# Cross-attention in a decoder layer: the two score pairs of a step are issued with the max products between them instead of the values product

## The chip, the cores and the metric

The kernel runs on one core of one Trainium2 chip. A core has five engines with instruction streams of their own: PE (TensorE, matrix products), DVE (VectorE), ACT (ScalarE), POOL (GpSimd) and SP (SyncE, here an issuer of DMAs). Each engine works through its stream in order, and the engines wait for one another on semaphores. The metric is device microseconds (us) of one launch. Before the change it is 1530.64 us, the median of three runs from 1525.64 to 1531.44.

## The reference, cut to what matters

One decoder layer on 8 sequences of 256 tokens with 512 features: gated linear attention, then cross-attention, then a mixture of 16 experts of which 4 are taken per token; a residual and a layernorm follow each. The change is in the cross-attention only, which in the reference is:

```python
q = jnp.einsum('oc,bct->bot', Wq, target) + bq[None, :, None]     # SIZE = 256 channels, 16 heads of 16
k = jnp.einsum('oc,bcs->bos', Wk, source) + bk[None, :, None]
v = jnp.einsum('oc,bcs->bos', Wv, source) + bv[None, :, None]
dot = jnp.einsum('bhdt,bhds->bhts', q, k) / math.sqrt(HEAD_DIM)    # T = S = 512
mask = target_mask[:, :, :, None] * source_mask[:, :, None, :]
dot = mask * dot - (1.0 - mask) * NEG
amap = jax.nn.softmax(dot, axis=-1) * mask
out = jnp.einsum('bhts,bhds->bhdt', amap, v)
```

## The kernel before, in words

**Tiling.** The cross-attention is a loop of N = 128 steps (lines 1560 to 1591 on PE, written out in full, not a hardware loop). A step n belongs to batch b = n // 16 and is step s = n % 16 of it. A batch has four groups of four heads; a group has four steps, one for each block of 128 source positions. A step computes, for four heads, the scores of 128 source positions against 512 targets, their exponentials, and adds the product with the values to the group's output.

**What PE issues for a step.**

- `scores(n, 0)` and `scores(n, 1)` (line 1316): two pairs of matmuls, one matmul per head, each into a whole PSUM bank of 128x512. A pair is issued only when the banks of both its matmuls are free: `bank` is called for the first and for the second ahead of the two matmuls (lines 1312 and 1313).
- `values(n - 2)` (line 1333): the products of the exponentials of two steps ago with the values, added up in the one PSUM bank `table` over the four steps of a group. It is the last to count up `pv_made`, by one for each step.
- `scores_max(n + 8, 0)` and `scores_max(n + 8, 1)` (line 1301): the scores of a later step in the other orientation, into two PSUM buffers `ps_a` of two banks each. DVE reduces each buffer to its row maxima (line 952), and PE may fill a buffer again when DVE has read it (`a_kept`, line 1298).
- in every step with s % 4 == 1, `turn_max` (line 1322): the maxima of the next group are transposed on PE.
- in most steps a projection or another small product: a piece of the next batches' queries, keys or values (lines 1269 and 1284), a transpose of finished tokens (line 1358), or router logits (line 1368). It is called the step's piece below.

**What ACT does for a step** (lines 881 to 909): two exponentials for the first score pair (line 750), two for the second, and the copy of the piece out of PSUM. In a step with s % 4 == 1, from n = 5 on, two more copies stand between the two pairs of exponentials: `keep_o` (line 758), which takes the finished output of a group out of `table`, and `keep_max` (line 733), which takes the transposed maxima. These 31 steps are called turn steps below, and one exponential is written exp(n, 0) to exp(n, 3).

**What sets the order.** The scores, the turned maxima and the pieces share a ring of three PSUM banks. `uses_of_ring` (line 271) lists all uses in one order, ACT empties them in this order, each copy counts `b_kept` up by one, and a use waits until the use three places ahead of it has been emptied:

```python
order += [("exp", n, 0), ("exp", n, 1)]
if n % NC == 1 and n // NC + 1 < NG * B:
    order.append(("max", n // NC + 1))
order += [("exp", n, 2), ("exp", n, 3)] + behind(n)      # behind(n): the step's piece
```

In the last eight steps, which have no max products, the ring has a fourth bank (line 296). The copy of a group's output waits for the last of that group's four values products:

```python
def keep_o(G):                                            # called in step n with G = n // 4 - 1
    act.wait_ge(pv_made, NC * G + NC)                     # NC = 4
```

With n = 4q + 1 this count is 4q, which is reached when `values(4q - 1)`, that is `values(n - 2)`, has ended: the one that PE issues in the same step. Three more streams touch this loop: ACT issues the load of the copied maxima into the score operands (`load_max`, line 742), SP moves the copied group output to where it is normalised (`move_heads`, lines 380 and 383), and DVE has, apart from the maxima, a reciprocal, layernorm moments and in the last two batches router work.

Of the kernel before, what the change touches and what calls it, by code (L numbers as in the profile page):

```python
# [15 lines left out]
B, L, D = 8, 256, 512  # L16
# [68 lines left out]
def attention(nc, A, S, x, R, V, stage, ident, table, consts2_loaded, in_loaded):  # L85
# [5 lines left out]
    NC, NG = T // P, 4  # L91
    STEPS = NG * NC
    N = B * STEPS
    LEAD = 2 * NC
# [9 lines left out]
    with ExitStack() as ctx:  # L104
# [198 lines left out]
        def half_of(b, o):  # L303
            return (2 * b + o) % SLOTS, (2 * b + o) // SLOTS
# [924 lines left out]
        def _(pe):  # L1229
            def bank(*use):  # L1230

                at = USE[use]
                if at < 2:
                    pe.wait_ge(q_kept, KC * LAST + at + 1)
                elif at < EARLY:
                    pe.wait_ge(b_kept, at - 1)
                elif at < WIDER + RING:
                    pe.wait_ge(b_kept, max(EARLY, at - RING + 1))
                elif at < WIDER + len(late_ring):
                    pe.wait_ge(a_kept[0], N)  # L1240
                else:
                    pe.wait_ge(b_kept, at - len(late_ring) + 1)
                if at in (4, 5):
                    pe.wait_ge((k_kept, v_kept)[at - 4], NT)
                if at == EARLY + RING - 1:
                    pe.wait_ge(t_lo, NT)
                return ring_bank(at)

            def project_qk(b, i, h):
                qk, o = i % 2, i // 2  # L1250
                if qk and b == 1 and o == 0 and h == 0:
                    pe.wait_ge(ctx_loaded[1], 16)
                if not qk and b < 2 and o == 0 and h == 0:
                    pe.wait_ge(y_stats, 3 * (2 * b + 2))
                if b >= 2 and o == 0 and not qk and h == 0:
                    pe.wait_ge(cut_step, CUT["x", b])
                if b >= 2 and o == 0 and qk:
                    pe.wait_ge(cut_step, CUT["ctx", b, h])
                out = bank("qk", b, i, h)
                cols = slice(h * C, (h + 1) * C)  # L1260
                if b < 2:
                    for c in range(2):
                        rhs = ctx_in[b % 2][:, c, cols] if qk else x[:, 2 * b + c, cols]
                        mm = nc.tensor.matmul(out[:, 0:C], w_qk[:, qk, c, o], rhs, start=(c == 0), stop=(c == 1))
                else:
                    passes = [(c, wi, xi) for wi, xi in SPLITS for c in range(2)]
                    for n, (c, wi, xi) in enumerate(passes):
                        rhs = (ctx_cut if qk else x_cut)[xi][:, c, cols]
                        mm = nc.tensor.matmul(out[:, 0:C], w_qk_cut[wi][:, qk, c, o], rhs, start=(n == 0), stop=(n == 5))
                mm.then_inc(b_made, 1)  # L1270
# [17 lines left out]
            def scores_max(k, i):  # L1288

                b, g, c = k // STEPS, k % STEPS // NC, k % NC  # L1290
                slot, turn = half_of(b, g // 2)
                p = 2 * (g % 2) + i
                if g % 2 == 0 and c == 0 and i == 0:
                    pe.wait_ge(rows_loaded[slot], 64 * (turn + 1))
                    for qk in range(2):
                        pe.wait_ge(stack_loaded[slot][qk], 16 * 6 * (turn + 1))
                if k > 0:
                    pe.wait_ge(a_kept[i], k)
                for e in range(2):
                    rows = slice(64 * e, 64 * e + ROWS_A)  # L1300
                    mm = nc.tensor.matmul(ps_a[i][:, e], q_stack[rows, slot, p, c * P:(c + 1) * P],  # L1301
                                          k_stack[rows, slot, p, :], start=True, stop=True)
                mm.then_inc(a_made[i], 1)

            def scores(n, i):

                b, g, c = n // STEPS, n % STEPS // NC, n % NC
                slot, _ = half_of(b, g // 2)
                p = 2 * (g % 2) + i
                if c == 0 and i == 0:  # L1310
                    pe.wait_ge(max_loaded[g % 2], 32 * (n // NC // 2 + 1))
                first = bank("exp", n, 2 * i)
                second = bank("exp", n, 2 * i + 1)
                for e, out in enumerate((first, second)):
                    rows = slice(64 * e, 64 * e + ROWS_B)
                    nc.tensor.matmul(out[:], k_stack[rows, slot, p, c * P:(c + 1) * P], q_stack[rows, slot, p, :],  # L1316
                                     start=True, stop=True).then_inc(b_made, 1)

            def turn_max(G):
                pe.wait_ge(max_step, 2 * G + 2)  # L1320
                out = bank("max", G)
                nc.tensor.transpose(out[0:32, 0:P], max_parts[:, G % 2].bitcast(F32), ident[:]).then_inc(b_made, 1)

            def values(n):

                b, g, c = n // STEPS, n % STEPS // NC, n % NC
                pe.wait_ge(b_kept, USE["exp", n, 3] + 1)
                if g == 0:
                    pe.wait_ge(v_filled, NC * b + c + 1)
                if c == 0 and n > 0:  # L1330
                    pe.wait_ge(o_kept, n // NC)
                for h in range(4):
                    mm = nc.tensor.matmul(ps_pv[32 * h:32 * h + 32, :], v_aug[:, b % 2, c, 4 * g + h, :],  # L1333
                                          probs[:, n % 3, h], start=(c == 0), stop=(c == NC - 1))
                mm.then_inc(pv_made, 1)
# [25 lines left out]
            def logits(b, tiles=(0, 1)):  # L1361
                if b == 0:
                    pe.wait_ge(R["loaded"], 80)
                out = bank("logits", b)
                for i in tiles:
                    pe.wait_ge(b_kept, USE["turn", 2 * b + i] + 1)
                    for c in range(KC):
                        mm = nc.tensor.matmul(out[:, i * E_:(i + 1) * E_], xT_r[:, i, c], R["w"][:, c, :],
                                              start=(c == 0), stop=(c == KC - 1))
                if 1 in tiles:  # L1370
                    mm.then_inc(b_made, 1)
# [188 lines left out]
            for n in range(N):  # L1560
                b, s = n // STEPS, n % STEPS
                scores(n, 0)
                if n >= 2:
                    values(n - 2)
                if s % NC == 1 and n // NC + 1 < NG * B:
                    turn_max(n // NC + 1)
                scores(n, 1)
                if n + LEAD < N:
                    scores_max(n + LEAD, 0)
                    scores_max(n + LEAD, 1)  # L1570
                if s == 0 and b >= 3:
                    logits(b - 3)
                if s in (2, 3, 4, 5) and b + 1 < B:
                    project_qk(b + 1, 2 + (s - 2) // 2, s % 2)
                if s in (6, 7, 10, 11) and b + 1 < B:
                    project_v(b + 1, (6, 7, 10, 11).index(s))
                if s in (8, 9) and 2 <= b < B - 1:
                    turn_x2(2 * (b - 2) + s - 8)
                if s in (4, 5) and b == B - 1:
                    turn_x2(2 * b - 4 + (4, 5).index(s))  # L1580
                if s == 13 and b == B - 1:
                    turn_x2(NT - 4)
                    turn_x2(NT - 3)
                if s in (6, 14) and b == B - 1:
                    logits(b - 2 if s == 6 else b - 1)
                if s in (1, 7, 14) and b == B - 1:
                    rank_tokens(nc, pe, R, K, (1, 7, 14).index(s), bank("rank", (1, 7, 14).index(s))).then_inc(b_made, 1)
                if s in (8, 10, 14) and b == B - 1:
                    spread_heads(NG * b + (8, 10, 14).index(s))
                if s >= 12 and b + 2 < B:  # L1590
                    project_qk(b + 2, (s - 12) // 2, s % 2)
# [1033 lines left out]
```

## Time and profile before

| what | value |
|---|---|
| median of three runs | 1530.64 us |
| the profiled execution | 1530.45 us |
| its span, first to last instruction | 1528.8 us |
| PE busy over the span | 1418.1 us (93%) |
| DVE busy | 952.5 us (62%) |
| ACT busy | 728.9 us (48%) |
| POOL busy | 864.1 us (57%) |
| cross-attention loop in the trace | about 309 to 757 us |

The trace numbers its times in microseconds from the first instruction. Each row of the timeline is a run of equal instructions: its start, how long the run lasts, the engine, the line of the kernel, the operation, what it writes and reads, how many instructions are in the run, and in brackets the time the engine was idle ahead of it and whom it waited for. A matmul's duration is its own latency; the next one starts earlier than it ends.

### The profile page before, as it was taken

How to read it: one execution, taken by the hardware profiler on the slowest of the kernel's cores; microseconds unless marked ns; L12 is line 12 of the kernel's file. 1: busy time of each engine (PE TensorE's matmuls, PEld its weight loads, DVE VectorE, ACT ScalarE, POOL GpSimd, SP SyncE). 2: the span in 40 equal slices, each digit the busy share in tenths (PEclk: the TensorE clock that was granted, in tenths of full speed). 3: DMA queues.
4: the chain of work that ended last, by engine and by line, in shares of the span. 5: the costliest groups of instructions: out<-in, count | busy, mean ns of one | idle time of the engine just before them, and what ended most of it. 6: DMA issues, size and time to landing. Idle time of an engine off the chain costs nothing. (4 is left out here: it accounts for less than half of the span.)

```text
span 1528.8 us, 26940 instructions
## 1 busy us (share of the span) xinstructions
PE 1418.1 (93%) x7502; PEld 1016.7 (67%) x7502; DVE 952.5 (62%) x1418; ACT 728.9 (48%) x1409; POOL 864.1 (57%) x704
## 2 busy tenths in 40 slices
PE   6999999789999999998959999999999999999990
PEld 5878888534444444443347888888888888888870
DVE  2334234778888888889865656555565555556554
ACT  4212221268777887876524434434444444444233
POOL 4435342545587667645557546676667677387322
PEclk9999999979999999999959999999999999999995
DMA  5202003454666675581157456666666676474436
GB/s 199 91 22 51 14 26 51 80 105 68 109 124 92 124 141 98 106 134 58 42 178 207 113 113 161 161 168 161 162 160 162 149 180 167 95 196 102 80 56 230
DMA packets 93408, 180.84 MB, mean 118 GB/s; under 512 B 19065, under 2 KB 21881, under 8 KB 92249
## 3 DMA queue, kind: packets, MB, share of 16 engines
q1 hardware_dynamic: 73800, 133.04, 34.9%
q0 software_dynamic: 18320, 45.59, 15.9%
q8 instruction: 70, 1.15, 0.3%
q10 hardware_dynamic: 1152, 0.52, 0.2%
q14 instruction: 66, 0.53, 0.1%
HBM read 116.04 MB, written 33.47 MB: 98 GB/s over the span
## 5 line engine op out<-in xcount | busy, mean ns | idle before, releaser
L952 DVE TENSOR_REDUCE stage<-ps_a 128x2 f32<-128x1024 f32 x256 | 300.0, 1218 | 71.1 <-PE ps_a L1301 70.5
L750 ACT ACTIVATE probs<-ps_b 128x512 f32<-128x512 f32 x504 | 274.8, 597 | 51.0 <-PE ps_b L1316 46.5
L2086 POOL TENSOR_TENSOR we_split<-we_raw,we_split 128x512 f32 (+1 forms) x192 | 248.8, 1533 | 75.8 <-ACT we_split L2077 74.2
L2411 PE MATMUL ps_y<-we_split,hT 128*128 x900 | 224.4, 398 | 2.8 <-issue 1.6
L2411 PE MATMUL ps_u<-we_split,xT 128*128 x900 | 226.1, 400 | 0.0
L2411 PE MATMUL ps_g<-we_split,xT 128*128 x900 | 218.6, 392 | 0.5 <-POOL we_split L2086 0.5
L2411 PEld LDWEIGHTS ps_g<-we_split,xT 128*128 128x128 f32 x900 | 170.0, 189 | 36.3 <-issue 0.9
L2411 PEld LDWEIGHTS ps_y<-we_split,hT 128*128 128x128 f32 x900 | 163.5, 188 | 34.2 <-issue 3.2
L2411 PEld LDWEIGHTS ps_u<-we_split,xT 128*128 128x128 f32 x900 | 163.4, 188 | 32.9
L2201 POOL DMA_INDIRECT scratch_acc<-x_keep,to_rows x75 | 119.6, 1594 | 114.0 <-issue 58.2
L2253 ACT ACTIVATE hT<-ps_h 128x512 fp32r<-128x512 f32 x75 | 44.8, 597 | 291.6 <-PE ps_h L2383 281.8
L1316 PE MATMUL ps_b<-stack 55*128 55x512 f32 x504 | 130.5, 503 | 12.4 <-ACT probs L750 7.6
L1333 PE MATMUL table<-probs,v_aug 128*32 128x512 f32 x1024 | 139.3, 617 | 0.2 <-ACT probs L750 0.2
L1316 PEld LDWEIGHTS ps_b<-stack 55*128 55x128 f32 x504 | 50.6, 187 | 122.9 <-ACT probs L750 106.2
L2191 POOL DMA_INDIRECT x_rows<-scratch_x,from_rows x78 | 77.7, 996 | 91.4 <-ACT from_rows L2261 64.3
L2354 DVE TENSOR_TENSOR ps_g<-ps_g,we_bias 128x512 f32<-128x512 f32 x75 | 52.5, 700 | 113.2 <-PE ps_g L2411 69.8
L2360 DVE TENSOR_TENSOR ps_u<-ps_u,we_bias 128x512 f32<-128x512 f32 x75 | 52.5, 700 | 87.9 <-PE ps_u L2411 86.7
L1301 PE MATMUL ps_a<-stack 53*128 53x512 f32 x512 | 91.8, 422 | 16.1 <-DVE stage L952 15.2
L2345 DVE SCALAR_TENSOR_TENSOR x_keep<-ps_y,row_weight,bw 128x512 f32<-128x512 f32 x75 | 56.4, 751 | 71.0 <-PE ps_y L2411 68.3
L1416 PE MATMUL ps_b<-stack,xT_split 128*128 128x512 f32 x384 | 93.1, 393 | 0.0
L2077 ACT ACTIVATE we_split<-we_raw 128x2048 f32 (+1 forms) x48 | 88.5, 1906 | 5.3 <-DMA we_raw<-in_w_expert 5.3
L1416 PEld LDWEIGHTS ps_b<-stack,xT_split 128*128 128x128 f32 x384 | 71.0, 188 | 14.4 <-issue 0.2
(345 smaller groups left out, 2207.7 us busy)
## 6 DMA issues: line engine op xcount, KB each, us to landing
we_raw<-in_w_expert SPq DMA_DIRECT2D x180, 256.0 KB
stack<-xT_raw SPq DMA_DIRECT2D x192, 128.0 KB, 5.7
we_bias<-in_b_expert SPq DMA_DIRECT2D x16, 768.0 KB, 4.7
stage<-in_w SPq DMA_DIRECT2D x5, 1024.0 KB, 5.3
xT_raw<-in_xT SPq DMA_DIRECT2D x4, 1024.0 KB, 6.8
x_tok<-in_x POOLq DMA_DIRECT2D x16, 256.0 KB, 3.1
acc_sb<-scratch_acc SPq DMA_DIRECT2D x8, 512.0 KB, 7.9
out<-res_sb SPq DMA_DIRECT2D x8, 512.0 KB, 4.5
```

Source lines behind the costliest of these rows:

```text
L750: nc.scalar.activation(probs[:, n % 3, h], src[:], ACT.Exp, scale=DH ** -0.5).then_inc(b_kept, 1)
L952: nc.vector.tensor_reduce(out[:, :, i, k % NC], ps_a[i][:], AX.X, ALU.max, negate=True).then_inc(a_kept[i], 1)
L1301: mm = nc.tensor.matmul(ps_a[i][:, e], q_stack[rows, slot, p, c * P:(c + 1) * P], k_stack[rows, slot, p, :], start=True, stop=True)
L1316: nc.tensor.matmul(out[:], k_stack[rows, slot, p, c * P:(c + 1) * P], q_stack[rows, slot, p, :], start=True, stop=True).then_inc(b_made, 1)
L1333: mm = nc.tensor.matmul(ps_pv[32 * h:32 * h + 32, :], v_aug[:, b % 2, c, 4 * g + h, :], probs[:, n % 3, h], start=(c == 0), stop=(c == NC ...
L1416: mm = nc.tensor.matmul(out[:], xT_split[:, xi, c, i * P:(i + 1) * P], w_split[w][:, wi, c, :], start=(n == 0), stop=(n == 3 * KC - 1))
L2077: nc.scalar.activation(dst, W["raw"][:, k], ACT.Copy).then_inc(W["hi"], 1)
L2086: nc.gpsimd.tensor_tensor(lo, W["raw"][:, k, c], hi, ALU.subtract).then_inc(W["lo"], 1)
L2191: pool.indirect_dma_start(x_rows[j][:], None, S["x2"], bass.IndirectOffsetOnAxis(from_rows[j][:], 0))\
L2201: pool.indirect_dma_start(S["acc"], bass.IndirectOffsetOnAxis(to_rows[j][:], 0), y[j], None, compute_op=ALU.add).then_inc(added, 16)
L2345: nc.vector.scalar_tensor_tensor(y[j], ps_y[:], weight[:, j, 1:2], bw[:, j % 2], ALU.mult, ALU.add).then_inc(y_ready, 1)
L2411: mm = nc.tensor.matmul(out[:], left[:, a, c], w[:, bass.ds(par, 1), k, b, c].squeeze(1), start=(n == 0), stop=(n == len(passes) - 1))
```

## The change

Within a step, PE issues the first score pair, then the first max product, the transpose of the maxima (in a step with s % 4 == 1), the second max product, then the second score pair, then the values product, then the piece. Before, the values product and the transpose stood between the two score pairs, and the max products behind the second. No instruction is added or taken out, and nothing of any other engine's stream is changed.

```diff
             for n in range(N):
                 b, s = n // STEPS, n % STEPS
                 scores(n, 0)
+                if n + LEAD < N:
+                    scores_max(n + LEAD, 0)
+                if s % NC == 1 and n // NC + 1 < NG * B:
+                    turn_max(n // NC + 1)
+                if n + LEAD < N:
+                    scores_max(n + LEAD, 1)
+                scores(n, 1)
                 if n >= 2:
                     values(n - 2)
-                if s % NC == 1 and n // NC + 1 < NG * B:
-                    turn_max(n // NC + 1)
-                scores(n, 1)
-                if n + LEAD < N:
-                    scores_max(n + LEAD, 0)
-                    scores_max(n + LEAD, 1)
                 if s == 0 and b >= 3:
                     logits(b - 3)
```

## Rows read from the trace of the kernel before

**Rows 1.** Busy time by stretch: length, PE, weight loads, DVE, ACT, POOL, clock, DMA
```profile
320.00:757.00 437.00, 415.88 (x2680) 192.85 (x2676) 364.69 (x458) 334.72 (x667) 269.99 (x238) 0.98 0.55 100
```

**Rows 2.** Timeline of one step with a projection, PE and ACT
```profile
363.69 0.50 PE L1316 MATMUL ps_b<-stack 55*128 55x512 f32 x2
...
364.12 1.06 PE L1333 MATMUL table<-probs,v_aug 128*32 128x512 f32 x8
364.28 1.09 ACT L750 ACTIVATE probs<-ps_b 128x512 f32<-128x512 f32 x2
365.12 0.50 PE L1316 MATMUL ps_b<-stack 55*128 55x512 f32 x2
365.45 0.64 PE L1301 MATMUL ps_a<-stack 53*128 53x512 f32 x4
...
366.02 0.50 PE L1269 MATMUL ps_b<-ctx_hi,w_qk_hi 128*128 128x256 f32 x2
...
366.91 0.50 PE L1316 MATMUL ps_b<-stack 55*128 55x512 f32 x2
```

**Rows 3.** Timeline, the end of the next step, which has no projection
```profile
368.34 0.50 PE L1316 MATMUL ps_b<-stack 55*128 55x512 f32 x2
...
368.88 1.09 ACT L750 ACTIVATE probs<-ps_b 128x512 f32<-128x512 f32 x2 [0.28 <-PE ps_b L1316]
...
369.62 0.50 PE L1316 MATMUL ps_b<-stack 55*128 55x512 f32 x2 [0.30 <-ACT probs L750]
```

**Rows 4.** Timeline of the turn step behind it, and of another's two ends
```profile
370.05 1.07 PE L1333 MATMUL table<-probs,v_aug 128*32 128x512 f32 x8
370.19 1.09 ACT L750 ACTIVATE probs<-ps_b 128x512 f32<-128x512 f32 x2 [0.22 <-PE ps_b L1316]
...
371.18 0.60 ACT L758 ACTIVATE o_pair<-table 128x512 f32<-128x512 f32 x1
371.42 0.51 PE L1316 MATMUL ps_b<-stack 55*128 55x512 f32 x2
371.67 0.25 ACT L733 ACTIVATE stage<-ps_b 32x128 fp32r<-32x128 f32 x1
...
371.92 0.60 ACT L750 ACTIVATE probs<-ps_b 128x512 f32<-128x512 f32 x1
371.96 0.62 ACTq L742 DMA_DIRECT2D stack<-stage  x1
...
372.66 0.50 PE L1316 MATMUL ps_b<-stack 55*128 55x512 f32 x2 [0.27 <-ACT probs L750]
...
518.78 0.50 PE L1316 MATMUL ps_b<-stack 55*128 55x512 f32 x2
...
522.41 0.50 PE L1316 MATMUL ps_b<-stack 55*128 55x512 f32 x2
```

**Rows 5.** The copy of a group's output: ns min/median/max, first and last start, its waits
```profile
L758 ACT ACTIVATE o_pair<-table x32: 598/607/687, 332.0 to 757.5; 128x512 f32<-128x512 f32 x32
...
PE table L1333: 1.2, 1
```

**Rows 6.** Waits of PE from 320 to 757 us: total, times, longest
```profile
PE ps_a L1301 <- DVE stage L952: 10.1, 17, 1.4
PE ps_b L1316 <- ACT probs L750: 5.4, 20, 0.4
```

**Rows 7.** Timeline of PE where it waited longest for DVE, and behind
```profile
714.19 0.50 PE L1301 MATMUL ps_a<-stack 53*128 53x512 f32 x2 [1.37 <-DVE stage L952]
...
717.10 1.93 PE L1333 MATMUL table<-probs,v_aug 128*32 128x512 f32 x8
718.97 0.79 PE L1316 MATMUL ps_b<-stack 55*128 55x512 f32 x2
```

**Rows 8.** Busy time by stretch there, columns as in rows 1
```profile
712.50:716.00 3.50, 1.50 (x8) 0.63 (x7) 3.47 (x6) 1.40 (x4) 2.98 (x5) 1.00 0.02 5
716.20:719.20 3.00, 3.00 (x14) 0.72 (x14) 1.73 (x2) 1.69 (x3) 2.79 (x4) 0.50 0.15 39
```

## The prediction

> **What bounds the kernel now.** I read three views in this order: busy time by stretch, the timeline of single steps, and the waits of PE. The stretches show that over 437.00 us of the loop PE is busy for 415.88 us, DVE for 364.69 and ACT for 334.72, at a granted clock of 0.98 of the full level [rows 1]. So 21.1 us, the difference for PE, is all that a better order could win in the loop. The timeline shows why PE is so full: in a step with a projection everything follows at the rate at which PE takes matmuls. From one start to the next, the first score pair takes 0.43 us, values 1.00, the second pair 0.33, the max products 0.57, the projection 0.89: 3.22 in all, and no wait in brackets [rows 2]. In a step without a piece there is one wait of 0.30 us, for ACT, ahead of the next step's first score pair [rows 3]. That wait gives a price that decides this case. From the start of a score pair to the start of its exponentials 0.54 us pass there (0.59 for the first pair, [rows 2]); one exponential lasts 0.60 and two in a row 1.09 [rows 3, 4]; and from the end of the first (368.88 + 0.60 = 369.48) to the pair that needed its bank 0.14 pass. **A pair that must wait for the pair ahead of it starts 0.59 + 0.60 + 0.14 = 1.33 us behind it, whatever PE has to do in between.** Before the change, PE has 0.43 + 1.00 = 1.43 us of work between first and second pair, so values just cover this wait.
>
> **The change part by part.** No instruction is added or removed, no DMA is issued from PE, and the other streams keep their order. What changes is what PE has in hand at each of three waits.
>
> *First, the second score pair in ordinary steps.* By the ring it needs the bank of exp(n, 0). Ahead of it now stand only the first pair and the max products, 0.33 + 0.57 = 0.90 us [rows 2]. It waits until 1.33, so 0.43 us are lost. Behind it come values with 0.43 + 1.00 and the piece with 0.89: 3.65 where 3.22 stood. The next first pair needs exp(n, 3), which is done 0.54 + 1.09 + 0.14 = 1.77 behind the second pair, and PE now has 2.32 of work there, so nothing is late next. The code has 67 ordinary steps with a projection (ten in each of batches 0 to 5, seven in batch 6) and five with logits: 72 x 0.43 = 31.0 us. An ordinary step without a piece loses the same wait and is rid of its old one: 1.33 + 0.43 + 1.00 = 2.76, against 0.43 + 1.00 + 1.28 (368.34 to 369.62, [rows 3]) = 2.71. I count nothing for these, nor for the five with a transpose, whose piece is shorter.
>
> *Second, the turn steps.* Their second pair needs exp(n, 1), because the maxima take a ring place in between. It already starts 1.80 us behind the first pair (369.62 to 371.42, [rows 3, 4]), and 0.57 + 1.09 + 0.14 gives the same 1.80; so nothing changes up to there. But now the values product comes behind it, and ACT's copy of the group's output waits for just this product, with the copy of the maxima and the step's last two exponentials queued behind it on ACT. Before, the copy began at 371.18, in the shadow of the second pair [rows 4]. Counted from the first pair, now: second pair 1.80, values 2.23, their end 1.07 later [rows 4] at 3.30, the copy at about 3.38. The last copy of the loop is one that waited for values [rows 5]; its delay I take as 0.08, as from the end of the score pair in rows 2 to its exponential (363.69 + 0.50 to 364.28, 0.09). The copy of the maxima follows 0.49 later and exp(n, 2) 0.25 after that (371.18, 371.67, 371.92, [rows 4]): 3.87 and 4.12. The piece needs the bank of the maxima: 4.12 + 0.14 = 4.26, whereas PE was free at 2.23 + 1.00 = 3.23. The next first pair needs exp(n, 3): 4.12 + 1.09 + 0.14 = 5.35; the piece ends ahead of that, at 4.26 + 0.89 = 5.15. So a turn step with a piece takes 5.35 instead of 3.63 (518.78 to 522.41, [rows 4]), 1.72 more. Without a piece the next pair needs only exp(n, 2): 4.12 + 0.60 + 0.14 = 4.86 instead of 3.04 (369.62 to 372.66), 1.82 more. Of the 31 turn steps, nine have no piece, 20 have one, and two lie in the last eight steps, where the ring has four banks and the second pair does not wait: 9 x 1.82 + 20 x 1.72 = 50.8 us, and I estimate 0.5 each for the last two. The bounds: nothing, if ACT had other work to cover the wait (it has none in its stream ahead of the copy), and 1.82 for all 31, 56 us.
>
> *Third, what hides and what is freed.* Steps get longer and DVE's work in a step stays the same, so DVE is late less often. PE waits 10.1 us for it in the loop, 17 times [rows 6], the longest ones in batch 7 [rows 7], where DVE is busy for 3.47 of 3.50 us [rows 8] and the added PE time is partly covered. I take off 7 us, between 0 and 10.1. The maxima of the next group are loaded by ACT's DMA, issued with exp(n, 2) (371.96, [rows 4]), and needed three steps after: the issue moves from 2.3 to 4.2 us into the step, but the time left grows from (3.63 - 2.34) + 2 x 3.22 = 7.7 to (5.35 - 4.2) + 2 x 3.65 = 8.5 us, so this costs nothing. SP's moves of the group's output begin some 2 us later and are wanted a good many steps after.
>
> *Fourth, the clock.* Where PE did 1.50 us of work in 3.50 [rows 8], the granted clock fell from 1.00 to 0.50, from 2.4 to 1.2 GHz, and the values product behind took 1.87 from start to start instead of 1.00 and a score pair lasted 0.79 instead of 0.50 [rows 2, 7]: with two pairs, 0.87 + 2 x 0.29 = 1.45 us for one fall. A turn step without a piece has waits of 0.5 and 1.6 us close together and comes near that; with a piece, the longest is 1.03. I expect two falls, 3 us; the bounds are none and one in each of the 29, 42 us.
>
> The sum: 31.0 + 50.8 + 1 - 7 + 3 = 78.8 us on the profiled execution's 1530.45 us (span 1528.8 and 1.65 around it), which stands 0.2 us under the median of the runs shown. **Forecast: 1609 us**, 5% slower.
>
> *A rule against this.* PE is busy for 95% of the loop by its matmul rows, its weight loads for 192.85 / 437.00 = 44%, DVE for 83% [rows 1]. The Trainium skill (Perfetto Trace Analysis, Identifying the Most-Contended Engine) says that the busy time of matmuls is a bad measure of how near PE is to its limit, that the share of weight loads is the better one, and that the engine with the highest occupancy is to be looked at first. By that rule it would be DVE here, with room on PE for the added waits, and the sum would be near zero. The trace sides with the other reading for this loop: a projection step has no wait of PE, and PE waits for DVE only 17 times in 128 steps [rows 2, 6].
>
> **The rivals.**
>
> *The copy's wait costs little, the ring's wait stays.* Were the group's copy not held by the same step's values product, only the first term would be left: 1530 + 31 less some of DVE's waits, 1551 to 1561. For it speaks that no row before shows the copy held but one, at the loop's end [rows 5]; against it, the count in the code, which can't be reached earlier.
>
> *The clock falls in nearly every turn step.* Then up to 42 us come on top: about 1650. For it: a fall at a wait of 1.37 and one more behind it [rows 7, 8]. Against: values and a score pair, 1.43 us of dense work, stand between the two waits of a turn step. The Trainium skill (TensorE: Matmul & The Clock Gate, A second HAM failure mode: psum-queue depth-cycling) describes a kernel in which many small idles while PSUM banks are cycled make the clock swing; in the 437 us of rows 1 a clock of 0.98 says that this loop hardly does so yet.
>
> *DVE sets the pace, and PE's waits hide.* If each step were in truth as long as DVE's work, PE's added waits would replace waits that it has anyway: 1530 us. Two reductions and the rest come to 364.69 / 437.00 of the time, so this could hold only in batch 7.
>
> *Faster.* The max products now stand at the step's head, so DVE gets its buffers earlier, and the waits of rows 3 and 6 vanish. At most PE's whole idle time goes: 1530 - 21 = 1509. It decides only if values, put behind the second pair, cover the next first pair (they do) and nothing else waits in their place; the 0.43 us per step speaks against it.
>
> **How the numbers follow.** The forecast's case 0.74 (its own range 1590 to 1632), the clock 0.09, the ring alone 0.08, no change 0.04, faster 0.05. The range reaches down to where DVE's waits all vanish and only the ring's cost stays, and up to a fall in each turn step: 1553 to 1655. A difference of 0.5%, 7.7 us, is about what a measurement can tell from none: slower 0.91, same 0.04, faster 0.05.
>
> **What would show it.** In the changed profile, second score pairs in projection steps start 1.33 us behind the first with a wait for ACT of some 0.3 to 0.4 us in the row, and such a step takes 3.65. In turn steps ACT has an idle time of about 1.7 us ahead of the output's copy, put down to PE's values product, and the projection behind waits about a microsecond for the copy of the maxima; the step takes about 5.35. PE's waits for DVE fall below 5 us. The prediction is wrong if turn steps stay under 4.5 us, if the second pairs start at 0.9, or if the granted clock of the loop goes below 0.9.

## The result and the profile after

The changed kernel takes **1638.24 us** (median of four runs, 1627.96 to 1654.51) where the kernel before takes 1531.04 (median of four): a ratio of 1.0687, 95% interval 1.066 to 1.0714. The ratio leaves out the run at 1654.51, which is over 1.5% slower than the fastest; the median takes it in and would be 1632.69 without it. Forecast were 1609, with a range of 1553 to 1655; the forecast's own case ended at 1632. The profiled execution of after is its fastest run, 1627.96 us with a span of 1626.3 us; before's was 1530.45. So 97.5 us are to be explained on the profiled executions, 105 by the ratio and 107 on the medians.

The first part of the page of after (engine, busy us, share of the span, instructions):

```profile
PE 1450.8 (89%) x7502; PEld 1026.9 (63%) x7502; DVE 928.7 (57%) x1418; ACT 725.3 (45%) x1409; POOL 864.0 (53%) x704
```

Busy time by stretch of after, columns as in [rows 1]: the loop, and eight microseconds of it that are looked at below.

```profile
320.00:848.00 528.00, 442.65 (x2643) 202.13 (x2642) 336.65 (x447) 328.97 (x661) 269.54 (x238) 0.93 0.45 81
378.00:386.00 8.00, 5.99 (x32) 2.70 (x28) 2.59 (x3) 4.46 (x10) 0.28 (x1) 0.79 0.34 70
```

The stretch is 91 us longer than the one of [rows 1]. DVE, which was busy for 364.69 of 437.00 us (83%), is now busy for 336.65 of 528.00 (64%): it doesn't set the pace. PE, busy for 95% before, now idles for 16% of the time. And the granted clock fell from 0.98 to 0.93.

The timeline of after: start, duration, engine and line, and in brackets the idle time ahead and who ended it. First an ordinary step with a projection (368.65 to 372.33, it answers to [rows 2]), then a turn step without a piece and the step behind it (375.10 on, [rows 3, 4]), then a turn step with a projection (392.59 to 397.83, [rows 4]). In this timeline and the ones below only the rows that a reading needs are shown.

```profile
368.65 0.50 PE L1316 MATMUL ps_b<-stack 55*128 55x512 f32 x2
369.00 0.63 PE L1301 MATMUL ps_a<-stack 53*128 53x512 f32 x4
369.99 0.50 PE L1316 MATMUL ps_b<-stack 55*128 55x512 f32 x2 [0.37 <-ACT probs L750]
370.43 1.06 PE L1333 MATMUL table<-probs,v_aug 128*32 128x512 f32 x8
371.42 0.50 PE L1269 MATMUL ps_b<-ctx_hi,w_qk_hi 128*128 128x256 f32 x2
372.33 0.50 PE L1316 MATMUL ps_b<-stack 55*128 55x512 f32 x2
...
375.10 0.50 PE L1316 MATMUL ps_b<-stack 55*128 55x512 f32 x2
376.91 0.50 PE L1316 MATMUL ps_b<-stack 55*128 55x512 f32 x2 [0.44 <-ACT probs L750]
379.85 0.50 PE L1316 MATMUL ps_b<-stack 55*128 55x512 f32 x2 [1.44 <-ACT probs L750]
381.38 0.74 PE L1316 MATMUL ps_b<-stack 55*128 55x512 f32 x2 [0.57 <-ACT probs L750]
382.05 1.93 PE L1333 MATMUL table<-probs,v_aug 128*32 128x512 f32 x8
...
392.59 0.50 PE L1316 MATMUL ps_b<-stack 55*128 55x512 f32 x2
394.42 0.50 PE L1316 MATMUL ps_b<-stack 55*128 55x512 f32 x2 [0.34 <-ACT probs L750]
394.85 1.06 PE L1333 MATMUL table<-probs,v_aug 128*32 128x512 f32 x8
395.98 0.60 ACT L758 ACTIVATE o_pair<-table 128x512 f32<-128x512 f32 x1 [1.71 <-PE table L1333]
396.48 0.25 ACT L733 ACTIVATE stage<-ps_b 32x128 fp32r<-32x128 f32 x1
396.64 0.57 ACT L750 ACTIVATE probs<-ps_b 128x512 f32<-128x512 f32 x1
396.78 0.51 PE L1269 MATMUL ps_b<-ctx_hi,w_qk_hi 128*128 128x256 f32 x2 [0.86 <-ACT stage L733]
397.83 0.50 PE L1316 MATMUL ps_b<-stack 55*128 55x512 f32 x2
```

Three things are to be seen. In the ordinary step the second pair starts 1.34 us behind the first, held by an exponential, and the step takes 3.68 where 3.22 stood. In the turn step values end ahead of the output's copy, ACT idles for 1.71 us until then, the projection waits 0.86 for the copy of the maxima behind it, and the step takes 5.24. And behind the turn step without a piece, which has two waits of 0.44 and 1.44 us close together, values last 1.93 us instead of 1.06: PE is at 1.2 GHz there, with a mean clock of 0.79 in these eight microseconds.

The waits of PE in the loop of after (who waited, for whom: us in total, times, longest), beside [rows 6], and then the one of ACT that matters:

```profile
PE ps_b L1316 <- ACT probs L750: 59.5, 126, 1.4
PE ps_b L1269 <- ACT stage L733: 10.4, 12, 0.9
PE ps_a L1301 <- DVE stage L952: 2.5, 4, 1.1
...
ACT o_pair L758 <- PE table L1333: 57.8, 32, 3.4
```

Score pairs wait for exponentials 126 times where they did 20 times; waits for DVE went from 10.1 to 2.5 us; and each of the 32 output copies now waits for values, where one did [rows 5].

### The profile page after: what moved, and what is told of

The parts are those of the page before. It is cut to its first block and busy times, and to the rows that moved or that the text cites. A ratio compares the mean times of both kernels' runs of the same rounds, so it can differ in the third digit from the quotient of the medians.

```text
span 1626.3 us, 26940 instructions
## 1 busy us (share of the span) xinstructions
PE 1450.8 (89%) x7502; PEld 1026.9 (63%) x7502; DVE 928.7 (57%) x1418; ACT 725.3 (45%) x1409; POOL 864.0 (53%) x704
## 5 line engine op out<-in xcount | busy, mean ns | idle before, releaser
L1316 PE MATMUL ps_b<-stack 55*128 55x512 f32 x504 | 134.2, 514 | 62.7 <-ACT probs L750 59.5
L2254 ACT ACTIVATE hT<-ps_h 128x512 fp32r<-128x512 f32 x75 | 44.7, 596 | 291.8 <-PE ps_h L2384 286.9
L1333 PE MATMUL table<-probs,v_aug 128*32 128x512 f32 x1024 | 151.3, 667 | 0.1
L1316 PEld LDWEIGHTS ps_b<-stack 55*128 55x128 f32 x504 | 54.5, 193 | 150.4 <-ACT probs L750 129.3
L1301 PE MATMUL ps_a<-stack 53*128 53x512 f32 x512 | 97.0, 432 | 8.4 <-DVE stage L952 8.4
```

## The experiments

Ten kernels were run, each against the kernel before on the same chip. They ran on several chips, so two of them are compared by their ratios to the kernel before, where 0.01 is 15 us. The edits are condensed, and are against the changed kernel, but for e7's and e10's, which are against the kernel before.

**e1, ordinary steps changed, turn steps as before.**

```diff
+                if s % NC == 1:
+                    values(n - 2); turn_max(...); scores(n, 1)
+                    scores_max(n + LEAD, 0); scores_max(n + LEAD, 1)
+                else:
                     scores_max(n + LEAD, 0); scores_max(n + LEAD, 1)
                     scores(n, 1); values(n - 2)
```

> The changed order in ordinary steps only; the turn steps (s % 4 == 1) keep the order of before. Theory A (second score pairs wait for the ring in ordinary steps, 0.43 us in 72 steps; the group's copy on ACT is held by the late values product in turn steps; the clock falls follow from the turn steps): turn steps are back at 3.63 and 3.04 us, ordinary steps with a projection stay at 3.67, the granted clock of the loop is back near 0.98: 1531 + 31 - 6 = 1556 us, between 1548 and 1566. Rival B (the clock falls come from the waits of all steps and carry most of the cost): the clock stays low and the time is 1585 or more.

Measured: 1585.83 us, ratio 1.0352 (1.0334 to 1.0371). The steps came out as worked out, 3.67 for an ordinary one and 3.61 and 3.07 for a turn step; the time was 20 us over the range. The timeline of e1, PE from a turn step's end into the step behind it, shows a cost that neither theory had:

```profile
396.54 0.66 PE L1301 MATMUL ps_a<-stack 53*128 53x512 f32 x4
...
398.02 0.50 PE L1316 MATMUL ps_b<-stack 55*128 55x512 f32 x2
398.36 0.42 PE L1301 MATMUL ps_a<-stack 53*128 53x512 f32 x2
399.41 0.50 PE L1301 MATMUL ps_a<-stack 53*128 53x512 f32 x2 [0.63 <-DVE stage L952]
399.74 0.40 PE L1316 MATMUL ps_b<-stack 55*128 55x512 f32 x2
```

The turn step does its max products last and the next step does them first. Two steps' worth stand 1.8 us apart, DVE's two reductions for one step take 2.36 us, and PE waits for a buffer, with the second pair behind it: 1.72 instead of 1.34, a step of 3.96. PE's waits for DVE in e1 come to 20.6 us in 37 times. Mixing the two orders has a price of its own, so the single parts don't add up to the whole.

That price is not all of the overshoot: the 27 steps behind a turn step take 3.96 instead of 3.67 where the clock is up, some 8 of the 30 us over theory A's 1556. Beside it stands the clock, which theory A had near 0.98 again. Busy time by stretch of e1, from 320 us to the loop's end:

```profile
320.00:809.00 489.00, 440.46 (x2660) 203.26 (x2662) 332.24 (x445) 330.90 (x664) 269.55 (x238) 0.92 0.49 88
```

The clock stays as low as in after, though turn steps are short again and PE's longest waits in the loop are 0.6 us for DVE and 0.5 for ACT. Rival B's two signs, a low clock and 1585 or more, both came. So the falls don't need the long waits of turn steps. Whether they follow here from the waits for the ring or from the new ones for DVE, e1 can't tell; e8 below has the former almost without the latter (1.4 us for DVE in 5 times).

**e2, turn steps changed, ordinary steps as before** (the same edit with the condition turned round).

> The changed order in turn steps only; ordinary steps keep the order of before. Theory A: ordinary steps with a projection are back at 3.22 us, turn steps stay at 5.24 with a piece and 4.75 without, which is 20 x 1.61 + 9 x 1.71 = 48 us, and the clock falls stay, 10 to 30 us: 1531 + 48 + 20 - 4 = 1595 us, between 1575 and 1612. Rival B (falls come from the waits of all steps): most of the falls go, 1575 or less.

Measured: 1627.59 us, ratio 1.065 (1.0629 to 1.0671), again over the range, and for the same two reasons: here an ordinary step's late max products are followed by a turn step's early ones, and PE waits for DVE 18.9 us in 33 times; and the clock is lower than in any other run, as the stretch from 320 us to the loop's end shows.

```profile
320.00:839.00 519.00, 458.51 (x2664) 206.27 (x2660) 345.96 (x451) 331.96 (x665) 270.23 (x238) 0.88 0.46 83
```

Turn steps where PE doesn't wait for DVE take 5.24, as in after, and ordinary ones 3.22, as before. Costs of 55 (e1) and 97 us (e2) against 107 for both together: read alone, these two would give the shares wrongly.

**e3, the new order on PE, with the output's copy moved behind the step's exponentials on ACT.**

```diff
                 exps(n, 0)
-                if s % NC == 1 and n > NC:
-                    keep_o(n // NC - 1)
                 if s % NC == 1 and n // NC + 1 < NG * B:
                     keep_max(n // NC + 1)
...
                     load_max(n // NC + 1)
+                if s % NC == 1 and n > NC:
+                    keep_o(n // NC - 1)
```

> The changed order on PE in all steps, but on ACT the copy of the group's output stands behind the step's last two exponentials and the load of the maxima, so that nothing is queued behind it that PE wants. Theory A: a turn step is 1.80 + 0.43 + 1.00 + 0.89 = 4.12 us with a projection and 3.23 without, no clock falls: 31 + 20 x 0.49 + 9 x 0.19 - 7 = 36 us over before, 1567 us, between 1555 and 1580. Rival (the turn step is long because PE has the transpose between the max products and the values product so late, not because of ACT's queue): turn steps stay near 5.2 us and the time stays at 1610 to 1640.

Measured: 1578.11 us, ratio 1.0302 (1.0284 to 1.0321). PE's order is that of after; only ACT's queue is another, and some 59 us are gone by the ratios. The timeline of e3 in the turn step without a piece:

```profile
374.76 0.50 PE L1316 MATMUL ps_b<-stack 55*128 55x512 f32 x2
...
376.33 0.25 ACT L733 ACTIVATE stage<-ps_b 32x128 fp32r<-32x128 f32 x1
376.59 0.49 PE L1316 MATMUL ps_b<-stack 55*128 55x512 f32 x2 [0.44 <-ACT stage L733]
...
378.01 0.50 PE L1316 MATMUL ps_b<-stack 55*128 55x512 f32 x2
...
378.51 0.60 ACT L758 ACTIVATE o_pair<-table 128x512 f32<-128x512 f32 x1 [0.33 <-PE table L1333]
```

The copy of the maxima and the last exponentials no longer stand behind a wait for values. The step takes 3.25 where after takes 4.75, and 1.44 us of PE's waiting ahead of the next pair are gone. With a piece it takes 4.15. That makes 20 x 1.09 + 9 x 1.50 = 35 us, of 44.7 between the two profiled executions (1627.96 and 1583.28). The clock rises too, but not to 0.98, so "no clock falls" was wrong; from 320 us to the loop's end:

```profile
320.00:803.00 483.00, 432.02 (x2652) 197.27 (x2646) 346.77 (x446) 332.15 (x662) 269.17 (x238) 0.95 0.49 90
```

**e4 and e6, after with more work on PE.** Six small matmuls (e4), or four ahead of a piece and six where there is none (e6), stand behind values in 28 turn steps. They write a part of a bank of which nothing is read, so they only fill PE's wait.

```diff
                     values(n - 2)
+                if s % NC == 1 and NC < n < N - LEAD:
+                    for i in range(4 if behind(n) else 6):
+                        nc.tensor.matmul(ring_bank(USE["max", n // NC + 1])[64:P, 0:P],
+                                         ident[:, 0:64], ident[:], start=True, stop=True)
```

> The changed kernel with six more matmuls of 128 columns (ident by ident, into a part of the maxima's bank that nothing reads) behind the values product of each of 28 turn steps, some 0.9 us of PE work where PE waits 1.0 us or more for the copies. Theory A with the clock falls as the missing part of the prediction: PE stays dense, the granted clock of the loop goes back to 0.97 or more, and the time falls though work is added: 1605 to 1622 us. Rival (the falls are not due to these waits, or the added work only adds): 1638 us or more, up to 1665.

> The changed kernel with fillers as in the run with six, but four where the turn step has a piece (0.97 us by that run's row, 1.45 for six) and six where it has none, so that none of them delays the piece. Theory A: turn steps with a projection go from 5.60 back to 5.24, no clock falls before batch 6: 1620 - 20 x 0.36 = 1613 us, between 1607 and 1618. Rival (the shorter filler leaves the clock falling): 1620 or more.

Measured: e4 1619.82 us, ratio 1.0584 (1.0567 to 1.0602); e6 1614.12 us, ratio 1.0553 (1.0531 to 1.0576), with runs from 1613.8 to 1616.8. The timeline of e4 shows that six are too many ahead of a piece (a turn step of 5.59, 394.17 to 399.76, where after takes 5.24); with four it takes 5.23. And busy time by stretch of e6, columns as in [rows 1]:

```profile
394.17 0.50 PE L1316 MATMUL ps_b<-stack 55*128 55x512 f32 x2
...
397.41 1.52 PE L1574 MATMUL ps_b<-ident 128*64 128x128 f32 x12
398.86 0.50 PE L1269 MATMUL ps_b<-ctx_hi,w_qk_hi 128*128 128x256 f32 x2
...
399.76 0.50 PE L1316 MATMUL ps_b<-stack 55*128 55x512 f32 x2
```

```profile
320.00:848.00 528.00, 472.55 (x2989) 232.84 (x2982) 346.61 (x462) 332.92 (x674) 276.36 (x244) 0.96 0.46 83
```

e6 has the steps of after, more to do on PE and nothing taken away, and it is some 20 us faster (ratio 1.0553 against 1.0687, whose intervals are apart; the medians are 24 apart). What differs is the clock: 0.96 in the loop instead of 0.93. It shows in the steps. Take the 26 steps that stand behind a turn step from the third group of batch 0 to the end of batch 6. In after 16 take 3.75 to 3.87, one 4.01, and nine 4.84 to 5.76. Six of these nine stand behind a turn step without a piece, of which there are nine; three behind one of the seventeen others. A tenth fall hides in one of the 16, which has no piece of its own and takes 3.84 where e6 has 2.98; it too stands behind a turn step without a piece. In e6 none takes over 4.01, and in the kernel before none over 3.44: together 112.7 us in after and 97.9 in e6. A little comes back on the other side, since three turn steps of e6 without a piece, each behind a step with logits, start at the low level and take 6.79 to 7.13, with the added matmuls slowed too (the 26 turn steps: 136.1 us in after, 139.5 in e6). The difference, 11.5 us, is near that of the two profiled executions, 11.2 (1627.96 and 1616.8, after's fastest run and e6's slowest). So some 20 of the 105 us are shown to be the clock's, by a change that only adds work to PE. What the falls left in e6 cost, three of them where none was expected before batch 6, this run does not show.

**e5, values ahead of all the rest:** scores, values, max products, scores, piece.

```diff
                 scores(n, 0)
+                if n >= 2:
+                    values(n - 2)
...
                 scores(n, 1)
-                if n >= 2:
-                    values(n - 2)
```

> Order in all steps: first score pair, values, max products (with the transpose between them), second score pair, piece. Now the second pair is late enough not to wait, and values are early, so the copy is not held; by the ring the next first pair has to wait instead: 1.77 us behind the second pair where a piece stands between, 1.28 where none does. Theory A: an ordinary step with a projection is 2.00 + 1.77 = 3.77 us (0.55 over before), one without a piece 3.28 (0.57 over), a turn step 4.13 and 3.64; 37 + 9 + 15 - 8 = 53 us over before, 1584 us, between 1570 and 1598, with the granted clock near 0.98 in the loop. Rival (it is only the place of the values product that hurts, in front of the second pair it costs nothing): 1531 us, at most 1540.

Measured: 1569.78 us, ratio 1.0249 (1.0213 to 1.0284), 0.2 us under the range, with a clock of 0.96 in the loop where 0.98 was expected. The timeline of e5 in an ordinary step:

```profile
381.71 0.49 PE L1316 MATMUL ps_b<-stack 55*128 55x512 f32 x2 [0.35 <-ACT probs L750]
382.14 1.06 PE L1333 MATMUL table<-probs,v_aug 128*32 128x512 f32 x8
383.13 0.72 PE L1301 MATMUL ps_a<-stack 53*128 53x512 f32 x4
383.70 0.39 PE L1316 MATMUL ps_b<-stack 55*128 55x512 f32 x2
...
385.35 0.50 PE L1316 MATMUL ps_b<-stack 55*128 55x512 f32 x2 [0.36 <-ACT probs L750]
```

Here values and max products lie between the pairs, the second one starts at 1.99 without a wait, and the wait turns up ahead of the next first pair, 1.65 behind the second. The step takes 3.64. So PE's work must be split over the two gaps between pairs so that each holds as much as ACT needs for the bank. The order of before does that, with 1.43 in the first and 1.79 in the second (363.69, 365.12, 366.91, [rows 2]); e5 has enough in the first and too little in the second.

**e7 and e8, only the place of values in turn steps.** e7 leaves the max products and all ordinary steps as before, and puts values behind the second pair in turn steps alone; e8 is after with values ahead of the max products in turn steps alone.

```diff
(e7)             scores(n, 0)
+                if s % NC == 1:
+                    turn_max(n // NC + 1); scores(n, 1); values(n - 2)
+                else:
+                    values(n - 2); scores(n, 1)
                 scores_max(n + LEAD, 0); scores_max(n + LEAD, 1)

(e8)             scores(n, 0)
+                if s % NC == 1 and n >= 2:
+                    values(n - 2)
...
                 scores(n, 1)
-                if n >= 2:
+                if s % NC != 1 and n >= 2:
                     values(n - 2)
```

> The max products stand at the end of every step, as before the change, and ordinary steps are those of before; only in turn steps the values product is put behind the second pair. So DVE is offered its work at an even pace, which the run with the changed order in turn steps alone did not do. Theory A (the copy of the group's output is held by the late values product): turn steps 5.24 with a piece and 4.75 without, ordinary steps 3.22; 48 us and 5 to 25 for clock falls: 1590 us, between 1575 and 1605. Rival (the held copy costs only with the max products ahead of the second pair): turn steps under 4.2, 1550 or less.

> The changed order, but in turn steps the values product stands behind the first pair, ahead of the max products, so that it is early for the copy and DVE's work still comes at an even pace. Theory A: ordinary steps with a projection 3.67 (72 x 0.44 = 32 us over before), turn steps 4.13 with a piece and 3.64 without (20 x 0.50 + 9 x 0.60 = 15 us over), no clock falls: 1531 + 47 - 7 = 1571 us, between 1560 and 1582. Rival (the clock falls because of the waits of ordinary steps): the loop's clock below 0.95 and 1590 or more.

Measured: e7 1595.35 us, ratio 1.0451 (1.0413 to 1.0488); e8 1579.85 us, ratio 1.032 (1.0283 to 1.0356). Neither puts two steps' max products next to each other as e1 and e2 do, so these are the cleaner halves: 69 and 49 us by the ratios. Some 14 of e8's are turn steps that its own order makes longer; without them the two make 104, where after has 105. The timeline of e7 in a turn step:

```profile
388.54 0.50 PE L1316 MATMUL ps_b<-stack 55*128 55x512 f32 x2
390.37 0.50 PE L1316 MATMUL ps_b<-stack 55*128 55x512 f32 x2 [0.77 <-ACT probs L750]
390.80 1.07 PE L1333 MATMUL table<-probs,v_aug 128*32 128x512 f32 x8
391.94 0.60 ACT L758 ACTIVATE o_pair<-table 128x512 f32<-128x512 f32 x1 [1.71 <-PE table L1333]
```

With values late, ACT idles for the same 1.71 us as in after, whatever stands at the step's head, and the turn step takes the same 5.24. In e8, with values early, turn steps take 4.06 to 4.08 and 3.58. The clock from 320 us to the loop's end, of e7 and then of e8:

```profile
320.00:810.00 490.00, 439.98 (x2664) 198.13 (x2668) 348.85 (x451) 331.92 (x665) 270.00 (x238) 0.93 0.50 88
320.00:801.00 481.00, 433.25 (x2654) 199.15 (x2646) 337.52 (x447) 333.28 (x663) 269.94 (x238) 0.95 0.50 90
```

Both lie under the 0.98 of before. e7 has the held copy and ordinary steps as before; e8 has no held copy, but PE waits for exponentials in ordinary and in turn steps, 0.8 us at the longest. The clock falls with either, and more with the first. e8 was worked out without falls, and came 9 us over its 1571.

**e9 and e10, one wait less strict.** A score pair waits for both its banks before its first matmul. Here each matmul waits for its own, in after (e9) and in the kernel before (e10).

```diff
-                first = bank("exp", n, 2 * i)
-                second = bank("exp", n, 2 * i + 1)
-                for e, out in enumerate((first, second)):
+                for e in range(2):
+                    out = bank("exp", n, 2 * i + e)
```

> The changed kernel, but each matmul of a score pair waits for its own bank only, right ahead of itself, where both waits stood ahead of the pair. Theory A (the second pair is held by the bank of its second matmul alone): the first matmul starts at 0.90 us behind the first pair and the second still at 1.33; as the second of the two sets what follows, values start between 1.55 and 1.76 instead of 1.76, so an ordinary step with a projection takes 3.46 to 3.67 and the time is 1615 to 1638 us, forecast 1628. Rival (the pair waits for something else, such as the operands of the exponentials or DVE): both matmuls still start at 1.33 and the time is that of the change, 1628 to 1655.

> The kernel before with the same edit: each matmul of a score pair waits for its own bank only. In its trace PE waits 5.4 us for ACT's exponentials in the loop, 20 times. Theory A: at most these are shortened, by some 0.1 to 0.2 us each: 1527 to 1531 us against 1531, forecast 1529. Rival (the extra wait instructions between the two matmuls cost PE more than they give): 1533 us or more.

Measured: e9 1615.23 us, ratio 1.0567 (1.0545 to 1.0589); e10 1530.31 us, ratio 0.9996 (0.9987 to 1.0005). The timeline of e9 in an ordinary step:

```profile
358.90 0.50 PE L1315 MATMUL ps_b<-stack 55*128 55x512 f32 x2
359.71 0.94 PE L1315 MATMUL ps_b<-stack 55*128 55x512 f32 x2
360.57 1.06 PE L1332 MATMUL table<-probs,v_aug 128*32 128x512 f32 x8
...
362.48 0.49 PE L1315 MATMUL ps_b<-stack 55*128 55x512 f32 x2
```

The pair's first matmul starts at 0.81, when PE comes to it; the second still waits for its bank. Values stand at 1.67 instead of 1.78, and the step takes 3.58 instead of 3.68. So the wait is one for a single bank, as the ring has it. In the kernel before, where values cover the wait, the same edit changes nothing that can be measured: no version here beats it.

## Why the prediction was right, and which term was mis-sized

*The ring's wait* was right in mechanism and size: 1.33 forecast and 1.34 measured from pair to pair, 3.65 forecast and 3.68 measured for the step. 72 steps cost 72 x 0.45 = 32 us, where 31.0 was said.

*The turn steps* were right as well: forecast 5.35 and 4.86, measured 5.24 and 4.75. The exponential follows the copy of the maxima after 0.16 (396.48 to 396.64), not 0.25 as in [rows 4], which makes nearly all of the difference. 20 x 1.61 + 9 x 1.71 = 47.6 us instead of 50.8; the last two turn steps, estimated at 1, cost 1.7. e7 shows that late values alone bring this about, and e3 that the cost lies in what stands behind the copy in ACT's queue: with the same order on PE and the copy moved back it is gone.

*DVE's waits* were forecast to give back 7 us and gave back 7.6 (10.1 to 2.5).

*One small term was missed.* Behind a turn step ACT is still at the late exponentials, and the second pair starts at 1.43 to 1.54 instead of 1.34: the step takes 3.77, 0.1 more, some 3 us over 29 steps.

*The clock was mis-sized.* The prediction counted two falls, 3 us, since a block of dense work stands between the two waits of a turn step. That was the step which failed: the block did not keep the clock up. In the profiled execution nine steps behind turn steps alone are 1.07 to 1.99 us longer than 3.77, together 14 us, and the tenth adds 0.9; and the 26 turn steps ahead of them take 136.1 us, where 17 x 5.24 + 9 x 4.75 makes 131.8, another 4.3, of which 3.2 are in three steps at the low clock (5.57 and twice 5.92). The sum on the profiled executions is then 32.1 + 47.6 + 1.7 - 7.6 + 3 + 14 + 0.9 + 4.3 = 96 of 97.5 us. The last 1.5 were not placed step by step.

A second way gives the clock's share as a whole. With the two levels of [rows 8], 1.00 and 0.50, a mean clock c over a span means 2 x (1 - c) of it at the low level: in the loop 2 x 0.02 x 437 = 17 us before and 2 x 0.07 x 528 = 74 after, 57 more. What such a microsecond costs shows in the runs of after. Three of them have clocks of 0.946, 0.943 and 0.936 on spans of 1626.3, 1631.0 and 1642.0 us, that is 176, 186 and 210 us at the low level: 15.7 us of span for 34 us, 0.46. By that the loop's 57 us cost 26, where 18 were counted from the steps, and the sum would be 104. The measured 97.5 lies between the two. Other runs bear the price out as an estimate: e3 and e8 are each at the low level for 0.1 x 483 = 48 us of the loop, 31 more than before, or 14 us of time; with the 36 and 40 us that were expected without falls that makes 50 and 54, and their profiled executions lie 52.8 and 50.7 above before's.

Of the 19 us between the forecast and the profiled execution the clock makes up most, 15 by the steps; the median stands another 10 higher. 1638 lies in the stated range, but above the 1632 at which the forecast's own case ended. The rival with a fall in nearly every turn step, 1650, is 12 us off where the forecast is 29 off, so on the time the rival with 0.09 came nearer than the case with 0.74. Its mechanism holds only in part: a fall came behind seven of nine turn steps without a piece, and behind three of seventeen with one. The prediction also looked for falls at turn steps' long waits alone, and e1 and e8, where PE's longest waits for ACT or DVE are 0.6 and 0.8 us, have clocks of 0.92 and 0.95. Which wait brings on which fall stays open. The sign by which the prediction would have been wrong, a loop clock below 0.9, did not come; 0.93 did.

The other rivals fell with the traces. The ring alone would have been 1551 to 1561, and e8, which is near it, has 1579.85, with turn steps 0.4 to 0.5 us longer than before and a clock of 0.95. (The range's lower end, 1530.45 + 31.0 + 1 - 10.1, comes to 1552 and not 1553.) DVE setting the pace would have left 1530, and the time rose by 107 us while DVE went from 83% to 64% busy. A faster kernel needed PE's waits to vanish, and they rose to 59.5 us on one line.

Two rules had been weighed. The Trainium skill (Perfetto Trace Analysis, Identifying the Most-Contended Engine) judges PE's room by the share of weight loads and by the share of peak FLOPs. By the former, 44% here, there would have been room for these waits; the latter was not worked out. The runs disagree for this loop, since 0.43 us of wait in a step came back as 0.46 us of step, and the measurement decides. The Trainium skill (TensorE: Matmul & The Clock Gate, A second HAM failure mode: psum-queue depth-cycling) describes small idles at PSUM banks that make the clock swing; here the trace agrees, with 0.98 turned into 0.93, and e6 shows the other half of it, since filling idles of the turn steps brought the clock back to 0.96.

## What to carry to other kernels

Where an engine writes into a ring of banks that another one empties, write down for each gap between two uses how long the bank takes to come back (here 1.33 us in one gap and 1.65 in the other), and put so much work into each gap; a reorder that moves work from one gap into another loses the difference in every step. Before a product is moved later, look at the queue of the engine that takes it up: what stands behind the one instruction that now waits is delayed too, and moving that instruction back in its own queue can be worth more than the order on the first engine (59 us here). Price waits on TensorE twice, as time and as clock, and try parts of a reorder only in variants where the parts still fit each other.

## What had not been expected

Work without a use made the kernel faster: four or six matmuls in a wait, 1.45 us for six in e4 (397.41 to 398.86, their row counts twelve), took some 20 us off in e6, and the clock rose from 0.93 to 0.96. And the strictness of a wait cost nothing where the wait wasn't there: the same three lines were worth 18 us by the ratios in after, and in the kernel before a difference of 0.4 us, within the measurement's error. Of the 18 us, 72 x 0.10 = 7 are seen in ordinary steps, and the trace of e9 shows the others in turn steps, which take 4.99 with a piece (362.48 to 367.47) and 4.09 without (377.52 to 381.62): 20 x 0.25 + 9 x 0.66 = 11. There the next pair's first matmul no longer waits for the bank of the second.
